# Front of a graph attention kernel: value products, threshold copies and value stores placed in another order

## The diff under test

Three threshold copies are in flight instead of six (the other three had used the attention's logit buffers). The orders of TensorE, ScalarE, VectorE and GpSimd in the front are rewritten: 50 pairs stand ahead of the last `ef` on TensorE instead of 38, the other 14 stand between the last `ef` and the counting, and the counting has none, where it had 11. The takes on ScalarE and the low parts on VectorE follow the pairs, so 12 takes leave the counting, all but one. Of the value stores, 9 is issued at the end of the node stage instead of in the counting; 10, 11 and 12, which were in the counting, and 13, which stood behind the first loads of the attention, are issued in the first two graphs of the attention.

```diff
-    TAUS, RING, MOM = 6, 3, 8
+    TAUS, RING, MOM = 3, 3, 8
-    LOW_AFTER = {(1, 2): 13, (3, 6): 14, (6, 3): 15}
-    STORED_AT = {8: (9,), 10: (10,), 12: (11,), 14: (12,)}
+    LOW_AFTER = {}
+    STORED_AT = {}
-    tb = [... for k in range(TAUS - FIRST_RELUS)] + [first_logits["y"][:, k] for k in range(FIRST_RELUS)]
+    tb = [sb(f"b_tb{k}", [P, N], F32)[:] for k in range(TAUS)]
...
-        nodes["store_wh"](e, 13)
...
# tables["vector"]: wh_low 10, 11, 12 become
+        nodes["wh_low"](e, 13)
+        nodes["wh_low"](e, 14)
+        nodes["wh_low"](e, 15)
...
# sync, after load_x(e, 15): store_wh 7 and 8, and now
+            store_wh(e, 9)
...
# tensor, from ef 9 on, after the change
             ef(e, 9)
             wh_pair(e, 6, 3)
             turn(e, 10, 0)
             turn(e, 10, 1)
             wh_pair(e, 7, 0)
             wh_pair(e, 7, 1)
             wh_pair(e, 7, 2)
             turn(e, 11, 0)
             wh_pair(e, 7, 3)
             ef(e, 10)
...
             ef(e, 14)
             turn(e, 15, 0)
             turn(e, 15, 1)
             wh_pair(e, 12, 0)
             wh_pair(e, 12, 1)
             ef(e, 15)
             wh_pair(e, 12, 2)
             wh_pair(e, 12, 3)
             tables["sum_e"](e)
             wh_pair(e, 13, 0)
             wh_pair(e, 13, 1)
             tables["sum_squares"](e)
             wh_pair(e, 13, 2)
             wh_pair(e, 13, 3)
             wh_pair(e, 14, 0)
             wh_pair(e, 14, 1)
             tables["turn_tau"](e)
             wh_pair(e, 14, 2)
             wh_pair(e, 14, 3)
             tables["turn_ends"](e)
             wh_pair(e, 15, 0)
             wh_pair(e, 15, 1)
             tables["spread_ends"](e)
             wh_pair(e, 15, 2)
             wh_pair(e, 15, 3)
-            tables["count"](e, 0, {3: (13, 1)})
-            tables["count"](e, 1, {0: (13, 2), 5: (13, 3)})
-            tables["count"](e, 2, {3: (14, 0)})
...
-            tables["count"](e, 7, {2: (15, 3)})
+            tables["count"](e, 0, {})
+            tables["count"](e, 1, {})
...
# scalar
-            tables["sign"](e, 0, {1: ((12, 3),), 4: ((13, 0),), 7: ((13, 1),)})
-            tables["sign"](e, 1, {4: ((13, 2),)})
...
+            tables["sign"](e, 0, {1: ((15, 3),)})
+            tables["sign"](e, 1, {})
...
# the attention's sync
+    LATE_STORES = {(0, 2): 10, (0, 6): 11, (1, 2): 12, (1, 6): 13}
+        in_x = [early["zx"][0][:], early["zx"][1][:], early["x1"][:],
+                early["y"][:].rearrange("p a b -> p (a b)").rearrange("p (t d) -> p t d", t=T)]
+        late_values = lambda b: in_x[b - (B - 6)]
+            def store_late(b):
+                e.dma_start(wh_dram[(b + 2) % B], late_values(b)).then_inc(wh_stored[2], 16)
...
+                if (b, t) in LATE_STORES:
+                    store_late(LATE_STORES[b, t])
+                if t == 4 and b == 2:
+                    e.wait_ge(wh_stored[2], 6 * 16)
                 if t == 4 and b == 1:
-                    for stored, n in zip(wh_stored, ((B - 8) // 2, (B - 8) // 2, 6)):
+                    for stored, n in zip(wh_stored, ((B - 8) // 2, (B - 8) // 2)):
                         e.wait_ge(stored, n * 16)
```

More of the change, by code:

```diff
@@ L356, in tables_programs @@
     left = sb("b_left", [P, 4, T, B], F32)
-    tb = [sb(f"b_tb{k}", [P, N], F32)[:] for k in range(TAUS - FIRST_RELUS)] + [first_logits["y"][:, k] for k in range(FIRST_RELUS)]
+    tb = [sb(f"b_tb{k}", [P, N], F32)[:] for k in range(TAUS)]
     above = sb("b_above", [P, RING, N], BF16)
@@ L570, in vector @@
             lefts.append(put(e.tensor_tensor(left[:, c], src, cell(k), ALU.subtract)))
-        nodes["wh_low"](e, 10)
+        nodes["wh_low"](e, 13)
         e.wait_ge(tab_pow, 1)
@@ L592, in vector @@
         e.tensor_copy(tau_rows[:], ptau[:, 0:P]).then_inc(tau_rows_ready, 1)
-        nodes["wh_low"](e, 11)
+        nodes["wh_low"](e, 14)
         lefts = []
@@ L644, in vector @@
         put(e.scalar_tensor_tensor(leaky[:], leaky[:], SLOPE, leaky[:], ALU.mult, ALU.max))
-        nodes["wh_low"](e, 12)
+        nodes["wh_low"](e, 15)
         for b in range(B):
@@ L790, in _ @@
             load_x(e, 10)
+            store_wh(e, 3)
             load_x(e, 11)
-            store_wh(e, 3)
             load_x(e, 12)
@@ L797, in _ @@
             store_wh(e, 5)
+            store_wh(e, 6)
             load_x(e, 15)
-            store_wh(e, 6)
             store_wh(e, 7)
             store_wh(e, 8)
+            store_wh(e, 9)
             tables["sync"](e)
@@ L822, in _ @@
             h_values(e, 6)
+            rstds(e, 8)
             h_values(e, 7)
-            rstds(e, 8)
             rstds(e, 9)
@@ L830, in _ @@
             h_values(e, 10)
+            rstds(e, 12)
             h_values(e, 11)
-            rstds(e, 12)
             rstds(e, 13)
             h_values(e, 12)
+            rstds(e, 14)
             h_values(e, 13)
-            rstds(e, 14)
             rstds(e, 15)
@@ L875, in _ @@
             turn(e, 5, 1)
+            wh_pair(e, 3, 1)
             turn(e, 6, 0)
-            wh_pair(e, 3, 1)
             wh_pair(e, 3, 2)
@@ L887, in _ @@
             wh_pair(e, 4, 2)
+            wh_pair(e, 4, 3)
             turn(e, 8, 0)
-            wh_pair(e, 4, 3)
             wh_pair(e, 5, 0)
@@ L893, in _ @@
             wh_pair(e, 5, 1)
+            wh_pair(e, 5, 2)
             turn(e, 9, 0)
-            wh_pair(e, 5, 2)
+            wh_pair(e, 5, 3)
             ef(e, 8)
             turn(e, 9, 1)
[L898 to L901, removed]
             wh_pair(e, 6, 0)
             wh_pair(e, 6, 1)
+            wh_pair(e, 6, 2)
+            ef(e, 9)
+            wh_pair(e, 6, 3)
+            turn(e, 10, 0)
+            turn(e, 10, 1)
@@ L904, in _ @@
+            wh_pair(e, 7, 0)
+            wh_pair(e, 7, 1)
+            wh_pair(e, 7, 2)
             turn(e, 11, 0)
-            wh_pair(e, 6, 2)
+            wh_pair(e, 7, 3)
             ef(e, 10)
             turn(e, 11, 1)
-            wh_pair(e, 6, 3)
-            turn(e, 12, 0)
+            wh_pair(e, 8, 0)
+            wh_pair(e, 8, 1)
             ef(e, 11)
[L911 to L923, removed]
             wh_pair(e, 8, 2)
             wh_pair(e, 8, 3)
-            turn(e, 15, 0)
-            ef(e, 14)
-            turn(e, 15, 1)
+            turn(e, 12, 0)
+            turn(e, 12, 1)
             wh_pair(e, 9, 0)
             wh_pair(e, 9, 1)
-            ef(e, 15)
             wh_pair(e, 9, 2)
@@ L933, in _ @@
             wh_pair(e, 9, 3)
-            tables["sum_e"](e)
+            ef(e, 12)
+            turn(e, 13, 0)
+            turn(e, 13, 1)
             wh_pair(e, 10, 0)
             wh_pair(e, 10, 1)
-            tables["sum_squares"](e)
             wh_pair(e, 10, 2)
             wh_pair(e, 10, 3)
+            ef(e, 13)
+            turn(e, 14, 0)
+            turn(e, 14, 1)
             wh_pair(e, 11, 0)
             wh_pair(e, 11, 1)
-            tables["turn_tau"](e)
             wh_pair(e, 11, 2)
@@ L944, in _ @@
             wh_pair(e, 11, 3)
-            tables["turn_ends"](e)
+            ef(e, 14)
+            turn(e, 15, 0)
+            turn(e, 15, 1)
             wh_pair(e, 12, 0)
             wh_pair(e, 12, 1)
-            tables["spread_ends"](e)
+            ef(e, 15)
             wh_pair(e, 12, 2)
             wh_pair(e, 12, 3)
+            tables["sum_e"](e)
             wh_pair(e, 13, 0)
-            tables["count"](e, 0, {3: (13, 1)})
-            tables["count"](e, 1, {0: (13, 2), 5: (13, 3)})
@@ L954, in _ @@
-            tables["count"](e, 2, {3: (14, 0)})
[L955 to L958, removed]
-            tables["count"](e, 7, {2: (15, 3)})
+            wh_pair(e, 13, 1)
+            tables["sum_squares"](e)
+            wh_pair(e, 13, 2)
+            wh_pair(e, 13, 3)
+            wh_pair(e, 14, 0)
+            wh_pair(e, 14, 1)
@@ new lines, in _ @@
+            tables["turn_tau"](e)
+            wh_pair(e, 14, 2)
+            wh_pair(e, 14, 3)
+            tables["turn_ends"](e)
+            wh_pair(e, 15, 0)
+            wh_pair(e, 15, 1)
+            tables["spread_ends"](e)
+            wh_pair(e, 15, 2)
+            wh_pair(e, 15, 3)
+            tables["count"](e, 0, {})
+            tables["count"](e, 1, {})
+            tables["count"](e, 2, {})
+            tables["count"](e, 3, {})
+            tables["count"](e, 4, {})
+            tables["count"](e, 5, {})
@@ L960, in _ @@
+            tables["count"](e, 6, {})
+            tables["count"](e, 7, {})
             tables["count"](e, 8, {})
@@ L1006, in _ @@
             take(e, 2, 2)
+            take(e, 2, 3)
             h_values(e, 6, range(0, 4))
-            take(e, 2, 3)
             take(e, 3, 0)
             turned_high(e, 5, 1)
+            h_values(e, 6, range(4, 6))
             turned_high(e, 6, 0)
-            h_values(e, 6, range(4, 6))
             take(e, 3, 1)
@@ L1016, in _ @@
             turned_high(e, 6, 1)
+            take(e, 3, 3)
             h_values(e, 7, range(4, 6))
```

(97 more changed lines are left out.)

## The computation

```python
# x (16, 1024, 256), adj (16, 1024, 1024), float32
h = relu(layernorm(x))
Wh = einsum('bnf,of->bno', h, W)              # the "values"
ei, ej = Wh @ a1, Wh @ a2                     # the "e and f"
att = ei[:, :, None] + ej[:, None, :]
att = bn(att, g1, b1)                         # statistics over graphs and columns
att = where(att >= 0, att, 0.2 * att)
att = bn(att, g2, b2)                         # statistics of the bent logits
att = softmax(att, axis=2) * adj
x = x + elu(bn(einsum('bij,bjo->bio', att, Wh), g3, b3))
# three more layers follow, which the change does not touch
```

## The kernel as it stood

| | before |
|---|---|
| median of 3 runs | 944.46 us (941.85 to 946.97) |
| the profiled execution | 947.47 us, span of its slowest core (core 6) 945.7 us |
| spans of the 8 cores | 932.7 to 945.7 us |
| TensorE busy | 861.2 us, 91% |
| VectorE busy | 784.4 us, 83% |
| ScalarE busy | 663.1 us, 70% |
| GpSimd busy | 302.2 us, 32% |

### Its profile

How to read it: one execution, slowest core, us unless ns; L and a number is a source line. 1 busy time by engine, 2 the same in 40 slices (tenths; PEclk the granted TensorE clock), 3 DMA queues, 4 the chain that set the end, 5 groups by cost and what they waited for, 6 DMA issues and landing times. The chain is left out here.

```text
span 945.7 us, 15629 instructions; the slowest of 8 cores (932.7 to 945.7 us)
## 1 busy us (share of the span) xinstructions
PE 861.2 (91%) x6000; PEld 524.9 (56%) x6000; DVE 784.4 (83%) x1216; ACT 663.1 (70%) x774; POOL 302.2 (32%) x176
## 2 busy tenths in 40 slices
PE   2899999972999999999999999999949999999998
PEld 2688898761443444444444444444515655766787
DVE  4899868798989999999999999999578855868852
ACT  2799868794877888889889998888355152453640
POOL 2343410001534435334435443443220123333420
PEclk9999999655999999999999999999969999999999
DMA  8488427780585678777788787677140002203001
GB/s 215 143 270 269 157 88 248 191 284 20 171 247 171 183 255 271 260 238 226 226 281 277 252 283 249 216 230 249 34 123 1 24 1 68 82 31 113 1 24 67
DMA packets 59033, 159.29 MB, mean 168 GB/s; under 512 B 5584, under 2 KB 28624, under 8 KB 55376
## 3 DMA queue, kind: packets, MB, share of 16 engines
q1 hardware_dynamic: 56368, 154.11, 50.7%
q0 software_dynamic: 2592, 4.20, 2.7%
HBM read 145.51 MB, written 16.97 MB: 172 GB/s over the span
## 5 line engine op out<-in xcount | busy, mean ns | idle before, releaser
L1390 PE MATMUL c_p_u<-c_masked,wh 128*128 128x512 f32 x904 | 398.1, 598 | 5.9 <-DVE c_masked L1635 5.9
L1390 PEld LDWEIGHTS c_p_u<-c_masked,wh 128*128 128x128 f32 x904 | 171.2, 191 | 212.1 <-issue 196.8
L1339 POOL TENSOR_TENSOR c_acc<-c_acc,c_prob 128x1024 f32<-128x1024 f32 x48 | 137.7, 2869 | 194.7 <-ACT c_prob L1485 129.6
L1485 ACT ACTIVATE c_prob<-c_y,exp_bias,bend_sign 128x1024 f32<-128x1024 f32 x128 | 157.0, 1232 | 30.7 <-DVE c_masked L1635 20.8
L1635 DVE TENSOR_TENSOR c_masked<-c_prob,adjr 128x1024 f32<-128x1024 f32 x128 | 161.8, 1283 | 0.0
L1622 DVE SCALAR_TENSOR_TENSOR c_y<-c_p_e,line_scale,c_y 128x1024 f32<-128x1024 f32 x127 | 156.2, 1263 | 5.4 <-ACT c_y L1467 4.6
L1467 ACT ACTIVATE c_y<-eb,relu_bias,relu_scale 128x1024 f32<-128x1024 f32 x125 | 152.4, 1232 | 1.6
L1339 POOL TENSOR_TENSOR c_acc<-c_prob 128x1024 f32<-128x1024 f32 x16 | 46.2, 2890 | 53.5 <-ACT c_prob L1485 53.5
L1339 DVE TENSOR_TENSOR c_acc<-c_acc,c_prob 128x1024 f32<-128x1024 f32 x48 | 58.4, 1217 | 0.1
L1997 POOL TENSOR_TENSOR adjr<-adjr,d_kept 128x1024 f32<-128x1024 f32 x16 | 40.0, 2520 | 56.3 <-DMA adjr<-in_adj 56.3
L1676 DVE CUSTOM_DVE_ANT_0 c_us<-c_us,c_rinv_all 128x1024 f32<-128x1024 f32 x26 | 31.7, 1219 | 12.7 <-DMA c_rinv_all<-z_dram 12.7
(11 more groups left out here) (477 smaller groups left out, 1743.5 us busy)
## 6 DMA issues: line engine op xcount, KB each, us to landing
adjr<-in_adj_t SPq DMA_DIRECT2D x128, 512.0 KB, 6.7
wh<-wh_dram SPq DMA_DIRECT2D x14, 1024.0 KB, 9.5
wh_dram<-d_adjt SPq DMA_DIRECT2D x10, 1024.0 KB, 7.0
d_zx<-in_x SPq DMA_DIRECT2D x8, 1024.0 KB, 7.7
eb<-e_dram SPq DMA_DIRECT2D x16, 512.0 KB, 7.5
adjr<-in_adj SPq DMA_DIRECT2D x16, 512.0 KB, 3.3
c_rinv_all<-z_dram SPq DMA_DIRECT2D x15, 512.0 KB, 5.0
b_tb<-tau_dram SPq DMA_DIRECT2D x9, 512.0 KB, 6.8
```

The lines of the kernel that those rows point to most:

```text
L1339: e.tensor_tensor(acc[:, b % 2, :], first, prob[:, g % PR, :], ALU.add).then_inc(acc_done, 1)
L1390: mm = e.matmul(p_u[:, o, half(h)], w, p, start=(t == 0 and n < 2), stop=(t == T - 1 and n >= len(terms) - 2), skip_group_check=True)
L1485: e.activation(prob[:, g % PR, :], y[:, g % YR, :], ACT.Exp, bias=shift[:, t, b:b + 1], scale=sg[:, t:t + 1]).then_inc(exp_done, 1)
```

## A guess before measuring

TensorE was taken to set the node stage's pace, VectorE the chain's and counting's floor. +9.5 (later chain) - 9.5 (counting) + 0.5 (stores) came to nearly nothing, tilted slightly to a gain: 943 us, range 934 to 953.

## Measured

Slower: a run takes 1.1% more time than it did.

| | before | after |
|---|---|---|
| median | 945.72 us | 959.59 us |
| ratio (95% interval) | | 1.0108 (1.0057 to 1.016) |
| the profiled execution | 947.47 us | 955.25 us |
| its slowest core | core 6, 945.7 us | core 3, 953.4 us |
| mean of its 8 cores | 941.0 us | 945.4 us |

The change made the kernel about 1.1% slower. In some executions the cores of a die are granted a lower clock and take some per cent longer; the medians of this table hold those too (one of 1004.4 us in the changed kernel), the ratio and all later figures leave them out.

The account below looks back on a forecast made before the run.

Parts of the forecast that it names:

- the stores at 0 to 1 us: Attention's first two graphs: the stores that leave counting and enter there were priced at 0 to 1 us.
- The last e and f: End of the node stage: 12 pairs moved ahead, 16 us of TensorE, start the chain 9 to 10 us later.
- idle time and a better clock: Node stage: TensorE's 8.8 us idle and about 3 us from its 0.97 clock were room for the moved pairs.
- The counting: Counting, 65.1 us, loses its 11 pairs; 80 compares at 0.70 us each make 56 us, returning 9 to 10 us.
- VectorE's floor: Counting: VectorE's own work of 54.57 us was taken as the least time the stage could need.
- Three copies instead of six: Threshold copies in counting: each has two graphs, about 7 us, to land, which should just do.

## Review

### Why the prediction was wrong

The forecast was next to no change, 943 us with a range of 934 to 953, as the sum of three terms: the last e and f 9 to 10 us later, because 12 value pairs come ahead of them; the counting 9 to 10 us shorter, because its 11 pairs leave; and 0 to 1 us for four stores moved into the attention. Measured were 959.59 us, 1.1% slower (ratio 1.0108, 1.0057 to 1.016).

**Main cause.** The change takes two burdens, pairs and stores, out of the counting, and the counting can give back only one of them in full, while each is paid for elsewhere. Mean over the cores, in us: the counting took 65.8 and 63.2 in two traces before, so about 64.5; with the four stores 10 to 13 alone moved 58.7 (5.8 less); with those stores put back and all else as in the change, so the pairs out, 54.9 (9.6 less); with both 53.1. That is 11.4 less and not 15.4, since VectorE's 80 compares then fill the stage to the end. The price was paid twice: the last e and f came 13.4 us later (141.0 against 127.6), and the attention took 3.5 us longer (444.1 against 440.6). The timed kernels agree: the stores moved alone gave a ratio of 1.0013, which cannot be told from no change, the order of the front without them 1.0039, and both 1.0108, more than the sum of the two, though the intervals leave open by how much.

**Why the two gains overlap.** What the counting gave back is VectorE's wait for TensorE, whose finished products free the buffers of the compares: 10.4 and 7.6 us a core in the two traces before, 3.7 with the stores alone moved, none with the pairs out. TensorE itself stopped there in the middle of rows of eight matmuls, between which the program has no wait. Stops of over 1 us took 9.3 and 7.8 us a core in the two traces before and 0.8 with the stores alone moved; with the pairs out there were none. So either move takes away most of the same stops, and the second has little left to take. All 64 of them in the two traces before ended 2.2 to 3.7 us after a 16 KB transfer had begun in the queue that the profile calls "instruction". That TensorE waited there for its instructions, held up by full DMA queues, is argued from this timing; no run tests it.

**The step that failed: the stores at 0 to 1 us.** No row stood behind this price. The DMA share of the first 24 us of the attention, 0.41 on core 6 in the kernel before, looks like room; in the next 24 us, where graph 1 lies, it was 0.74:

```profile
230.00:254.00 24.00, 20.73 (x43) 9.11 (x44) 23.33 (x21) 20.99 (x19) 10.90 (x13) 0.83 0.41 132
254.00:278.00 24.00, 22.74 (x90) 9.98 (x89) 20.67 (x19) 19.72 (x18) 11.91 (x4) 1.00 0.74 216
```

Into graph 1 the change put two of the four stores, beside its adjacency tiles (512 KB loads that VectorE's mask instructions need), the first value load and the loads of the inverse sums. Adjacency tiles there landed in a median 10.3 us instead of 5.6 on that core, two masks on VectorE waited 4.7 us, and on the mean of the cores the first 24 masks (three graphs) took 88.5 us instead of 84.6. With the stores put back where they had been, and nothing else undone, they took 84.6 us again and the kernel fell from 1.0108 to 1.0039. The Trainium skill, DMA: Bandwidth & Descriptors, section Queues, rings and completion order, says that the copies SyncE issues use one ring on each DMA engine, whose descriptors are consumed in order; the late tiles behind SyncE's stores agree with that, and with the same bytes cut into quarters and spread over four graphs the first 24 masks took 84.5 us. But that kernel still had an attention of 442.0 us and a ratio of 1.0054 (1.0014 to 1.0094), so order in the queue isn't shown to be all.

**The last e and f: mis-sized.** 12 pairs of 1.33 us are 16 us; I let idle time and a better clock absorb 6 to 7 of them. The measured delay is 13.4 us on the mean of the cores; on the core that I had read it is 10.0 us, so that there the number came right. On the mean, TensorE's busy time in the stage grew by 13.9 us at a granted clock of 0.98 instead of 0.95, and its idle time fell only from 8.1 to 7.6 us (8.8 to 7.1 us on the core that I had read). One wait explains most of what stayed: TensorE stands 4.9 us before the change, and 5.3 us after, ahead of the `ef` of the first graph, at 27 us into the span, where no later pair can be put. The first line below is of the kernel before, the second of the changed one, TensorE in order of time.

```profile
27.07 1.01 PE L297 MATMUL a_pe_ef<-a_u_parts,eb 128*128 128x4 f16 x32 [4.92 <-DVE eb L210]
```

```profile
26.62 1.01 PE L297 MATMUL a_pe_ef<-a_u_parts,eb 128*128 128x4 f16 x32 [5.33 <-DVE eb L210]
```

**The counting: the size was about right, the reason only in part.** I took the pace of the last 24.5 us before, 0.70 us a compare, and said 56 us; it is 53.1, under the 54.57 us that I had called VectorE's floor. (The 21.27 us of TensorE that I gave to 11 pairs belong to 144 matmuls, which are 12 pairs; the sum doesn't use them.) I credited the gain to the pairs alone: they bring it down to 54.9 us, the last 1.8 us are the stores'. With the stores put back VectorE waited 1.6 us for late threshold copies, in the changed kernel under 0.1. That the stores' leaving had a worth of its own in the old order, 5.8 us, I didn't put into the sum; it was the very gain that the new order could not have again.

**Three copies instead of six: right, with the stores gone.** They land in 3.9 us, and with six copies the counting took 53.3 us and the kernel a ratio of 1.0093 (1.0054 to 1.0132), the same within the intervals.

**What stays open.** The stages explain 5.8 us on the mean core: 13.4 of delay, less 11.4 of counting, 0.3 between counting and first mask, 3.5 of attention. The time is that of the slowest core, and its ratio is 1.0108, about 10 us. The two views divide it differently. By the mean of the cores over all timed executions, the order of the front costs more (943.9 us with the stores put back, 6.2 us above the 937.7 before) and the stores less (946.4 us after, another 2.5 us). By the slowest core it is the other way round, as its distance from the mean differs: 8.1 us before, 4.7 us with the stores put back, 9.9 us in the changed kernel; why is not known. So both parts are shown to cost; how the 1.1% divides between them depends on the view. Nor is it settled why moving two of the stores from graph 1 to graphs 3 and 4 brought nothing in the timed runs (ratio 1.0099): in its one trace graph 5 got 1.5 us longer, and that execution was the fastest of its kernel.

### What to carry to other kernels

When a change takes two burdens off one stage, price them together: find the engine that will fill the stage once one is gone (here VectorE at 53.1 us), and count only what lies above it. Work that is moved, not removed, is to be priced at the busiest moment of its new place, by the time its neighbours take to land, and not by the stage's mean DMA share. And idle time counts as room only if the moved work may stand where it lies.

### What the runs showed of the hardware

In the changed kernel, on core 6, TensorE was granted half clock (0.50 in the row, 1.2 of 2.4 GHz) for nearly the whole counting, and that cost nothing: it was busy 39.06 of 48.00 us and VectorE 47.95. It had run pair matmuls at full clock up to the counting, and none in it.

```profile
165.00:213.00 48.00, 39.06 (x962) 31.22 (x959) 47.95 (x73) 46.95 (x45) 0.00 (x0) 0.50 0.56 176
```

A threshold copy of 512 KB (one row sent to 128 partitions) took a median 6.8 us to land before, with six in flight and stores among them, and 3.9 us in the changed kernel, with three in flight and no store. Each part counts: with six in flight and no store it took 5.0 us, with three in flight and the stores back 5.9 us (each on the slowest core).

TensorE's stops in the counting before stand above: 9.3 and 7.8 us a core, in the middle of rows of matmuls, each ending 2.2 to 3.7 us after a 16 KB transfer of the "instruction" queue began. In the changed kernel eight such transfers a core ran in the counting, and TensorE had no such stop.
